# Graph attention: masked scores written to SBUF, ScalarE's copies and exps taken two by two

### What is the reference?

```python
h = jnp.maximum(_layernorm(x, axis=-1), 0.0)
q = (h @ Wq + bq).reshape(b, n, H, HD)      # k and v alike
scores = jnp.einsum('bqhd,bkhd->bhqk', q, k) / jnp.sqrt(jnp.float32(HD))
scores = scores + (1.0 - adj)[None, None, :, :] * -1000000000.0
attn = jax.nn.softmax(scores, axis=-1)
out = jnp.einsum('bhqk,bkhd->bqhd', attn, v).reshape(b, n, d)
return x + (out @ Wo + bo)
```

### What was edited?

VectorE writes the masked scores to `probs` in SBUF instead of back into PSUM, and the scores of k+2 wait for the masking of k. The exp works in place on `probs`. The wait for the transposes of the tile that held the `probs` buffer moves from ScalarE to VectorE. ScalarE goes by two tiles: both copies of the halves, then both exps. Queries and keys of the next pair of heads are loaded in twelve transfers instead of eight, spread over the steps of the loop.

```diff
@@ queue of transfers
-            def load_qk(b, pair):
+            def load_qk(b, pair, n):
...
+                if n < 8:
+                    hd, low, rows = n // 4, n // 2 % 2, tops[n % 2]
+                    sp.dma_start((q_hh, q_ll)[low][rows, par, hd].bitcast(F32),
+                                 qk_d[b, pair, (QHI, QLO)[low], hd * HD:(hd + 1) * HD]).then_inc(qk_loaded[par], 16)
+                else:
+                    low, h = (n - 8) // 2, n % 2
+                    sp.dma_start(k_hl[tops[h], par, :, low * BANK:(low + 1) * BANK].bitcast(F32),
...
-                    if k % (2 * UT) == 2 * UT - 1 and not (last and pair >= PAIRS - 2):
-                        wait_apart(sp, scored, b * BT + (k + 1), sp_passed)
-                        load_qk(b + (pair + 2) // PAIRS, (pair + 2) % PAIRS)
+                    n = k % (2 * UT)
+                    if n < QK_PARTS and not (first and pair == 0) and not (last and pair == PAIRS - 1):
+                        if n == 0:
+                            wait_apart(sp, scored, b * BT + k, sp_passed)
+                        load_qk(b + (pair + 1) // PAIRS, (pair + 1) % PAIRS, n)
@@ ScalarE
                 act.wait_ge(masked, b * BT + (k + 1))
-                if not (isinstance(b, int) and b == 0 and k < QBUFS):
-                    act.wait_ge(turned[1], b * BT + (k - (QBUFS - 1)))
-                nc.scalar.activation(probs[:, j, :], s_ps[k % 2][:, :], ACT.Exp, bias=low[:, j:j + 1], scale=-1.0,
+                nc.scalar.activation(probs[:, j, :], probs[:, j, :], ACT.Exp, bias=low[:, j:j + 1], scale=-1.0,
                                      accum_out=total[:, j:j + 1]).then_inc(exp_done, 1)
...
-                for k in range(BT):
+                if first:
+                    exp(b, 0)
+                for k in range(1, BT, 2):
                     if k % UT == TAKE_AT and (not first or k >= TAKE_BACK * UT):
                         o_high(b, k // UT - TAKE_BACK)
                     if not first or k >= LAG:
                         keep_half(b, k - LAG)
+                        keep_half(b, k + 1 - LAG)
                     exp(b, k)
+                    if not (last and k == BT - 1):
+                        exp(b, k + 1)
@@ VectorE
+                if not (isinstance(b, int) and b == 0 and k < QBUFS):
+                    dve.wait_ge(turned[1], b * BT + (k - (QBUFS - 1)))
                 wait_apart(dve, scored, b * BT + (k + 1), dve_passed)
-                ps = s_ps[k % 2][:, :]
-                nc.vector.tensor_tensor_reduce(ps, ps, mask[:, qt, :], 1.0, 3.0e38, ALU.add, ALU.min,
-                                               low[:, j:j + 1]).then_inc(masked, 1)
+                nc.vector.tensor_tensor_reduce(probs[:, j, :], s_ps[k % 2][:, :], mask[:, qt, :], 1.0, 3.0e38, ALU.add,
+                                               ALU.min, low[:, j:j + 1]).then_inc(masked, 1)
@@ TensorE
-                    pe.wait_ge(exp_done, b * BT + (k - 1))
+                    pe.wait_ge(masked, b * BT + (k - 1))
```

More of the change, by code:

```diff
@@ L405, in attend_stage @@
     UT = 8
+    QK_PARTS = 12
     US = 2 * PAIRS
@@ L471, in _ @@
         def _(sp):
-            def load_qk(b, pair):
+            def load_qk(b, pair, n):
                 QHI, QLO, KHI, KLO = range(4)
[L474 to L481, removed]
+                par = pair % 2
+                tops = (slice(0, HD), slice(HD, P))
+                if n < 8:
[5 more added lines that the diff above has]
+                    sp.dma_start(k_hl[tops[h], par, :, low * BANK:(low + 1) * BANK].bitcast(F32),
+                                 qk_d[b, pair, (KHI, KLO)[low], :, h * BANK:(h + 1) * BANK]
+                                 .rearrange("(h p) n -> p h n", h=2)).then_inc(qk_loaded[par], 16)
             def load_v(b, pair):
@@ L518, in flush @@
                     sp.wait_ge(y_stored[i], 8 * T * b)
-            load_qk(0, 0)
+            for n in range(QK_PARTS):
+                load_qk(0, 0, n)
             load_v(0, 0)
-            load_qk(0, 1)
+            for n in range(QK_PARTS):
+                load_qk(0, 1, n)
             every_batch(sp, batch, flush)
@@ L579, in batch @@
                         keep_half(b, k - LAG)
+                        keep_half(b, k + 1 - LAG)
                     exp(b, k)
+                    if not (last and k == BT - 1):
+                        exp(b, k + 1)
             def flush(b):
                 o_high(b, -2)
-                for k in range(-LAG, 0):
+                for k in range(1 - LAG, 0):
                     keep_half(b, k)
@@ L650, in score @@
                 if k % (2 * UT) == 0:
-                    pe.wait_ge(qk_loaded[par], b * (128 * PAIRS // 2) + 128 * (k // (4 * UT) + 1))
+                    pe.wait_ge(qk_loaded[par], b * (16 * QK_PARTS * PAIRS // 2) + 16 * QK_PARTS * (k // (4 * UT) + 1))
                 if not (first and k < 2):
-                    pe.wait_ge(exp_done, b * BT + (k - 1))
+                    pe.wait_ge(masked, b * BT + (k - 1))
                 queries = slice(qt * P, (qt + 1) * P)
```

### What does the profiler show before the change?

How to read it: one execution, slowest core, us unless ns; L and a number is a source line. 1 busy time by engine, 2 the same in 40 slices (tenths; PEclk the granted TensorE clock), 3 DMA queues, 4 the chain that set the end, 5 groups by cost and what they waited for, 6 DMA issues and landing times.

```text
span 4157.4 us, 85530 instructions
## 1 busy us (share of the span) xinstructions
PE 3899.3 (94%) x33280; PEld 2599.7 (63%) x33280; DVE 2551.6 (61%) x5117; ACT 2126.7 (51%) x3606; POOL 1310.2 (32%) x1158
## 2 busy tenths in 40 slices
PE   7999999999979999999999999999999999999998
PEld 6888888888745555555555555555555555655554
DVE  5434343434267666676767677776767667676765
ACT  3222222222156556565656566565656566565654
POOL 0000000000034444444444444444444444444443
PEclk9999999999989999999999999999999999999999
DMA  5535353535344434444344434434443444434441
GB/s 207 212 151 213 150 215 148 216 147 218 142 115 103 107 89 101 117 103 105 91 105 104 108 100 112 112 85 108 101 115 89 105 98 117 108 90 112 100 108 46
DMA packets 186714, 517.10 MB, mean 124 GB/s; under 512 B 19200, under 2 KB 19200, under 8 KB 186368
## 3 DMA queue, kind: packets, MB, share of 16 engines
q1 hardware_dynamic: 186368, 512.31, 42.8%
HBM read 310.91 MB, written 201.33 MB: 123 GB/s over the span
## 4 chain that ended last, share of the span: by engine, by line
PE 40%; issue 13%; DVE 12%; ACT 7%; DMA 0%; SPq 0%; DVEq 0%; ACTq 0%
PE s_ps L658 11%; PE t_ps L672 10%; PE o_ps L688 10%; PE y_ps L700 9%; DVE s_ps L597 9%; ACT probs L558 3%; ACT pT L564 3%; DVE low L597 1%; DVE pT L608 1%; ACT oT_hi L572 1%; DVE xy L621 1%; DMA k_hl<-qk_scratch 0%; DVE oT_lo L615 0%; DVEq L60 0%; SPq L477 0%
## 5 line engine op out<-in xcount | busy, mean ns | idle before, releaser
L530 POOL TENSOR_SCALAR probs<-probs,recip 128x1024 f32<-128x1024 f32 x1024 | 1151.0, 1124 | 2810.1 <-DVE recip L603 2810.1
L558 ACT ACTIVATE probs<-s_ps,low 128x1024 f32<-128x1024 f32 x1024 | 1142.7, 1116 | 888.7 <-DVE low L597 830.5
L597 DVE CUSTOM_DVE_ANT_0 s_ps<-s_ps,mask 128x1024 f32<-128x1024 f32 x1024 | 1254.4, 1225 | 114.3 <-PE s_ps L658 114.3
L608 DVE COPY pT<-t_ps 128x512 f32<-128x512 f32 x1024 | 698.3, 682 | 745.2 <-PE t_ps L672 744.9
L672 PEld LDWEIGHTS t_ps<-ident,probs 64*128 64x128 f32 x16384 | 653.8, 140 | 689.3 <-issue 638.5
L688 PE MATMUL o_ps<-pT,v_sb 128*64 128x512 f32 x4096 | 1011.7, 613 | 10.1 <-issue 9.4
L672 PE MATMUL t_ps<-ident,probs 64*128 64x64 f32 x16384 | 722.5, 226 | 168.2 <-ACT pT L564 108.8
L658 PE MATMUL s_ps<-k_hl,q_hh 64*128 64x512 f32 x4096 | 741.6, 432 | 39.7 <-DMA k_hl<-qk_scratch 24.6
L564 ACT COPY pT<-t_ps 128x512 f32<-128x512 f32 x1024 | 594.2, 580 | 237.3 <-PE t_ps L672 234.6
L688 PEld LDWEIGHTS o_ps<-pT,v_sb 128*64 128x64 f32 x4096 | 252.4, 137 | 387.4 <-issue 359.9
L658 PEld LDWEIGHTS s_ps<-k_hl,q_hh 64*128 64x128 f32 x4096 | 341.7, 190 | 149.1 <-ACT probs L558 76.8
(11 more groups left out here) (58 smaller groups left out, 3823.5 us busy)
## 6 DMA issues: line engine op xcount, KB each, us to landing
qk_scratch<-hi_out SPq DMA_DIRECT2D x128, 512.0 KB, 2.6
qk_scratch<-lo_out SPq DMA_DIRECT2D x128, 512.0 KB, 2.6
q_hh<-qk_scratch SPq DMA_DIRECT2D x128, 512.0 KB, 6.4
q_ll<-qk_scratch SPq DMA_DIRECT2D x128, 512.0 KB, 9.7
k_hl<-qk_scratch SPq DMA_DIRECT2D x256, 256.0 KB, 11.6
xs<-in_x SPq DMA_DIRECT2D x16, 2048.0 KB, 9.1
v_scratch<-v_out SPq DMA_DIRECT2D x16, 2048.0 KB, 13.6
v_sb<-v_scratch SPq DMA_DIRECT2D x64, 512.0 KB, 3.4
```

The source lines that it names most:

```text
L530: nc.gpsimd.tensor_scalar(probs[:, j, :], probs[:, j, :], recip[:, j:j + 1], 1.0, ALU.mult, ALU.mult).then_inc(normed, 1)
L558: nc.scalar.activation(probs[:, j, :], s_ps[k % 2][:, :], ACT.Exp, bias=low[:, j:j + 1], scale=-1.0, accum_out=total[:, j:j + 1]).then_inc ...
L597: nc.vector.tensor_tensor_reduce(ps, ps, mask[:, qt, :], 1.0, 3.0e38, ALU.add, ALU.min, low[:, j:j + 1]).then_inc(masked, 1)
L608: nc.vector.tensor_copy(pT[:, half, hd, :, (2 * (qt % 4) + 0) * HD:(2 * (qt % 4) + 1) * HD], t_ps[0][:, :].rearrange("p (t n) -> p t n", t ...
```

### What were the times without the change?

| what | value |
| --- | --- |
| median of three runs | 4158.93 us (4158.02 to 4163.33) |
| the profiled execution, its span | 4159.02 us, 4157.4 us |
| TensorE, weight loads, VectorE, ScalarE, GpSimd busy | 94%, 63%, 61%, 51%, 32% of the span |
| TensorE busy from 2000 to 2700 us | 654.08 of 700.00 us |
| granted TensorE clock, mean of the span | 0.988 of full speed |
| exp of a tile (L558, from PSUM) | 1116 ns, 1024 times |
| copy of half a tile on ScalarE (L564, from PSUM) | 580 ns, 1024 times |
| masking of a tile on VectorE (L597, PSUM to PSUM) | 1225 ns, 1024 times |
| normalization on GpSimd (L530) | 1124 ns, 1024 times |

### What did the forecast say?

TensorE was taken to set the attention stage's pace (busy 654 of 700 us), interrupted by ScalarE. Two waits saved less the exp's price, 65 + 60 - 25 = 100 us off 4159, gave 4059 us, range 4015 to 4110.

### What happened to the run time?

Change in run time: -2.8%.

The changed kernel took 4045.65 us (median of four runs, 4037.62 to 4051.83), against 4159.26 us before: a ratio of 0.9724, 95% interval 0.9703 to 0.9745, or 114 us less. The profiled execution took 4041.71 us, with a span of 4040.1 us and a granted clock of 0.992 (0.988 before).

A forecast was written before the change was run, and what follows sets the result against it.

The forecast's parts named there:

- Loads keep their bytes and are asked for at the same point, with slack: Loads of queries and keys: bytes and request point unchanged, with slack; no term for them in the forecast sum.
- The second wait should all but vanish: about 65 us: Score weight loads' 66.4 us wait for the exp freeing the score buffer; release by masking saves about 65 us.
- I count 60 of the 100 us: Transposes' 100.8 us wait for ScalarE's copy of the tile before; second copy no longer behind an exp, saving 60 us.
- The normalization as next limit: GpSimd's normalization, needed by the same transposes, becomes the next limit, 0.37 us earlier than the copy's.
- The price of reading SBUF: ScalarE's exp, now reading SBUF, allowed 0.1 to 0.2 us more, giving back some 25 us.
- the forecast's other case: SBUF slows exp per element, 0.43 us for 1024; ScalarE outlasts TensorE's pair, kernel near 4190 us; slower given 0.05.

### Why was the prediction right in number and half wrong in cause?

The kernel got 114 us faster, 4159 to 4046 us; 4059 was forecast, in a range of 4015 to 4110. The forecast gave the whole gain, 100 us, to VectorE's and ScalarE's new order, and nothing to the loads. That split is wrong.

The main cause, by a little more than half, is the loads: the twelve smaller transfers put alone into the kernel before made it 58 us faster (4101.03 us), and taking them back out of the changed kernel made that 70 us slower (4115.16 against 4045.65 us). The engines' part, VectorE's write to SBUF and ScalarE's order together, is worth 45 us with the eight loads of before and 55 us with the twelve. The two parts alone add up to 103 of the 114 us, nearly the whole.

- **"Loads keep their bytes and are asked for at the same point, with slack": the step that failed.** It judged the loads by when their own data is needed, and that was right: TensorE does not wait for queries or keys. But the loads share the transfer engines with TensorE's own instructions, and late instructions stop it. With eight loads in a burst of some 220 GB/s, a 16 KB packet of instructions landed some 2 us after TensorE had run dry, in the middle of 16 transposes that wait for nothing. At that place TensorE stood still for 3.31 us in the kernel before (3.59 us with the engines' part added) and went on 1.5 us after the landing; in the changed kernel the same packet came 1.9 us early and there was no stop. Such stops happened 18 times for over 2 us in the kernel before (51.9 us in all) and 8 times after (22.8 us; one of the 8, at the end of the stage, is a wait for a copy). Around the end of 14 of the 18 the granted clock fell to its lower level, half of 2.4 GHz; 64 us were spent there before and 36 after. With the twelve loads alone in the kernel before, the standstills lost 39.3 us and the lower clock 34 us, of which half is lost work, 17 us: an estimate of 56 of the measured 58 us.
- **The best evidence that the burst does it:** with each of the twelve transfers made to wait for its own tile, 3997.88 us were measured, 48 below the changed kernel, with one standstill left of 8 and the same wait for GpSimd (55.9 against 53.4 us). One run shows that the burst is not enough by itself: with the normalization halved and the loads issued as in the changed kernel, no packet stopped TensorE for 2 us either. What moved the packets there stays open.
- The Trainium skill, in Runtime: NRT & Kernel Launch, Instruction fetch mechanics, says that an engine's instructions come in 16 KiB blocks over a DMA queue of the sequencer's own while it executes, at a cost that is mostly hidden. The traces agree on the blocks (239 packets of 16384 bytes on that queue) and not on the hiding, under a burst of loads. The Trainium skill, in DMA: Bandwidth & Descriptors, Queues, rings and completion order, says that a DMA engine goes round its queues packet by packet, so a block would have to share with the loads; the traces show the late landing, not the order inside an engine.
- **"The second wait should all but vanish: about 65 us": the wait did, the time did not.** Writing the masked scores to SBUF alone removed that wait of 66.4 us and won 33 us; part of it was waited out at the copy, whose wait grew from 96.0 to 111.9 us between 1300 and 3980 us. Adding the two waits as if they were independent was the second mistake.
- **"I count 60 of the 100 us" of waits for the copy, for ScalarE's order (both copies, then both exps): right in size, in part by luck.** The order alone won 61 us (4099.12 us). But with the eight loads in place the standstills fell with it, from 51.9 to 29.3 us, and the time at the lower clock from 64 to 47 us: counted as above, an estimate of some 31 of the 61 us, which the forecast did not have. As for the waits, the copy's went, and the exp's grew from 62 to 113 us between 1300 and 3980 us.
- **The parts do not add up with eight loads.** The write to SBUF alone won 33 us, the order alone 61 us, both together 45 us (4115.16 us): 21 standstills instead of the order's 9, and 118 us at the lower clock instead of 47. Counted as above, the standstills and the clock cost some 39 us more than in the kernel before, so the engines' waits had given some 84 us. In the changed kernel the same count, an estimate, gives 43 of the 114 us to standstills and clock and the other 71 us to the waits. So the waits fell by more than the 45 to 55 us that the engines' part is worth, and standstills that it brought took the difference. A quicker TensorE needs its instructions sooner, and without the twelve loads that is where a part of the engines' gain went. That TensorE's waits for the exp had let the instructions catch up fits these counts but was not tried by itself.
- **The normalization as next limit: right for the waits, small in time.** The transposes' wait for GpSimd is 53.4 us in the changed kernel and 7.4 us with the normalization halved. That kernel was 61 us faster (3984.8 us), but it had lost its standstills too, and the changed kernel with paced loads, which kept the wait, was only 13 us slower than it.
- **The price of reading SBUF: too high.** 25 us were set against 0.1 to 0.2 us more per exp; the exp took 39 ns more (1155 against 1116). The row it was taken from, a 512-element operation of 804 ns with scale and bias from memory, was no measure of the reading. Its difference from the copy's 580 ns is 224 ns, where the forecast's other case had 217; that case, 4190 us with 0.43 us more per exp, is out by the same 39 ns.

That the sum came out near is luck: a gain that was counted too high, 100 us where the engines' part gave 45 to 55 net of the standstills that it brought, and one that was not counted, the loads' 58 to 70 us, nearly cancelled.

### What carries over to other kernels?

Idle time of TensorE that the profile puts down to "issue", in the middle of instructions that wait for nothing, is a row to follow before a prediction: look at the instruction queue and at what else the transfer engines carry at that moment. In a long unrolled kernel, a burst of loads that is in good time for its data can still cost time; cutting it won 58 us here, and pacing it by the work, one transfer per tile, another 48 us. When a change has two parts, a total that fits proves neither of them.

### What did the runs show of the hardware?

TensorE's instructions are traffic like any other: 239 packets of 16 KB for 33280 matmuls and as many weight loads, about one per 12 to 13 us in the attention stage, and after a late one TensorE resumed 1.2 to 1.7 us after it landed. The changed kernel's queues (packets, MB, share of 16 engines):

```profile
q1 hardware_dynamic: 190464, 512.32, 42.2%
q8 instruction: 239, 3.92, 0.4%
```

Cutting q's loads from 512 to 256 KB, with the bytes unchanged, brought one such packet from 2.0 us late in the kernel before to 0.5 us early with the twelve loads alone. A standstill of 3.59 us was followed by a granted clock of 0.61 over the next 7.8 us: 0.39 of 7.8 us, an estimate of 3.0 us, comes on top of the standstill.
